# A selective-scan recurrence: one product in every second sequence goes from GpSimd to VectorE

### What does this kernel compute?

```python
def _mamba(x, W_in, conv_w, conv_b, W_x, W_dt, b_dt, A_log, D_skip, W_out):
    ...
    u = jax.nn.silu((xc + conv_b[:, None]).transpose(0, 2, 1))
    x_dbl = u @ W_x.T
    dt = jax.nn.softplus(x_dbl[..., :dt_rank] @ W_dt.T + b_dt)
    Bs = x_dbl[..., dt_rank:dt_rank + D_STATE]
    Cs = x_dbl[..., dt_rank + D_STATE:]
    A = -jnp.exp(A_log)
    def step(h, inp):
        dt_t, B_t, C_t, u_t = inp
        dA = jnp.exp(dt_t[..., None] * A)
        h = dA * h + (dt_t * u_t)[..., None] * B_t[:, None, :]
        return (h, jnp.einsum('bdn,bn->bd', h, C_t))
    ...
    y = ys.transpose(1, 0, 2) + u * D_skip
    return y * jax.nn.silu(z) @ W_out.T
```

### What does the change do?

The set of pooled units depends on the parity of the sequence. Sequences 0, 2, 4 and 6 keep units 1, 4, 6, 8, 10, 12 and 14; in sequences 1, 3, 5 and 7 the pooled units are 1, 4, 6, 9, 12 and 14. So units 8 and 10 are VectorE's there and unit 9 is GpSimd's, and units 7 and 8, and 10 and 11, stand next to each other as units of VectorE. The counts in the waits follow from the new sets.

```diff
-        POOLED = (1, 4, 6, 8, 10, 12, 14)
-        NP = len(POOLED)
+        POOLED = ((1, 4, 6, 8, 10, 12, 14), (1, 4, 6, 9, 12, 14))
...
-        bb = [sb(f"bb_{i}", [DI, L]) for i in range(2 if NP else 0)]
-        dbu = [sb(f"dbu_{i}", [DI, L]) for i in range(NDB if NP else 0)]
+        bb = [sb(f"bb_{i}", [DI, L]) for i in range(2)]
+        dbu = [sb(f"dbu_{i}", [DI, L]) for i in range(NDB)]
...
         def pooled(u):
-            return u % NS in POOLED
+            return u % NS in POOLED[u // NS % 2]
 
         def pool_count(u):
-            return NP * (u // NS) + sum(1 for n in POOLED if n < u % NS)
+            return sum(1 for v in range(u) if pooled(v))
...
             if s >= 2:
-                dve.wait_ge(pooled_done, NP * (s - 1))
+                dve.wait_ge(pooled_done, pool_count(NS * (s - 1)))
...
-                for i in range(2 if NP else 0):
-                    sp.wait_ge(bb_in[i], 16 * ((NP * (s - 1) + 1 - i) // 2))
+                for i in range(2):
+                    sp.wait_ge(bb_in[i], 16 * ((pool_count(NS * (s - 1)) + 1 - i) // 2))
```

### What does the profiler show before the change?

How to read it: one execution, slowest core, us unless ns; L and a number is a source line. 1 busy time by engine, 2 the same in 40 slices (tenths; PEclk the granted TensorE clock), 3 DMA queues, 4 the chain that set the end, 5 groups by cost and what they waited for, 6 DMA issues and landing times.

```text
span 748.4 us, 10687 instructions
## 1 busy us (share of the span) xinstructions
PE 606.9 (81%) x3591; PEld 253.4 (34%) x3591; DVE 571.0 (76%) x589; ACT 440.4 (59%) x662; POOL 471.2 (63%) x250
## 2 busy tenths in 40 slices
PE   4866786887886777876968888988888778999996
PEld 2311121221221222211212223345755235776761
DVE  4498998998998999999999999255564345666644
ACT  3987577578578578577676654444545225555541
POOL 7379999999999999999999999510002110000002
PEclk9998798899998998997898999999999899999999
DMA  4499676566666575666665763000000000000001
GB/s 98 99 291 317 203 251 236 194 256 236 222 229 229 209 262 199 250 244 217 233 236 198 254 229 133 1 1 1 1 12 1 4 19 1 2 1 1 2 1 60
DMA packets 33120, 105.43 MB, mean 141 GB/s; under 512 B 6934, under 2 KB 7455, under 8 KB 33055
## 3 DMA queue, kind: packets, MB, share of 16 engines
q1 hardware_dynamic: 31958, 103.94, 40.8%
q10 hardware_dynamic: 776, 0.55, 0.3%
q0 software_dynamic: 320, 0.13, 0.1%
HBM read 98.84 MB, written 2.10 MB: 135 GB/s over the span
## 4 chain that ended last, share of the span: by engine, by line
PE 43%; DVE 16%; issue 15%; POOL 14%; ACT 8%; DMA 2%; DVEq 0%; SPq 0%; POOLq 0%; ACTq 0%
DVE hh_all L1451 7%; POOL dbu L1761 7%; PE py L716 6%; PE py L229 6%; POOL hc L1750 6%; PE pb L198 6%; PE px L252 5%; DVE pb L1446 4%; PE pb L928 2%; PE pb L704 2%; PE px L743 1%; DMA cc<-scr 1%; PE px L681 1%; PE py L952 1%; PE px L242 1%
## 5 line engine op out<-in xcount | busy, mean ns | idle before, releaser
L1750 POOL TENSOR_TENSOR hc<-hh_all,cc 128x1024 f32<-128x1024 f32 x128 | 299.5, 2376 | 2.3 <-DVE hh_all L1451 1.3
L716 PE MATMUL py<-hc,w_cst 64*64 64x512 f32 x1024 | 156.5, 671 | 25.8 <-POOL hc L1750 17.5
L1451 DVE TENSOR_TENSOR_SCAN hh_all<-da,pb 128x1024 f32<-128x1024 f32 x72 | 164.6, 2286 | 2.5
L1764 POOL TENSOR_TENSOR yg<-w_xs 128x512 f32<-128x512 f32 x10 | 12.6, 1266 | 239.8 <-DVE w_xs L1586 150.2
L1451 DVE TENSOR_TENSOR_SCAN hh_all<-pb,dbu 128x1024 f32<-128x1024 f32 x56 | 127.6, 2279 | 17.1 <-POOL dbu L1761 13.7
L1761 POOL TENSOR_TENSOR dbu<-bb,dtu_all 128x1024 f32<-128x1024 f32 x56 | 133.1, 2377 | 0.0
L704 PE MATMUL pb<-bc,w_sel 128*128 128x512 bf16 x144 | 48.8, 424 | 64.6 <-DVE hh_all L1451 62.0
L1172 ACT ACTIVATE pb<-dt_all,w_aneg 128x1024 f32<-128x1024 f32 x56 | 62.6, 1117 | 58.6 <-DVE hh_all L1451 57.1
L1446 DVE TENSOR_TENSOR pb<-pb,dtu_all 128x1024 f32<-128x1024 f32 x72 | 87.5, 1215 | 1.8 <-DVE dtu_all L1432 0.2
L286 DVE TENSOR_REDUCE gate_all<-pb 128x1 f32<-128x1024 f32 (+7 forms) x64 | 60.4, 985 | 29.4 <-PE pb L198 14.7
L1172 ACT ACTIVATE da<-dt_all,w_aneg 128x1024 f32<-128x1024 f32 x72 | 80.5, 1137 | 0.5
(11 more groups left out here) (291 smaller groups left out, 947.5 us busy)
## 6 DMA issues: line engine op xcount, KB each, us to landing
cc<-scr SPq DMA_DIRECT2D x128, 512.0 KB, 4.3
bb<-scr SPq DMA_DIRECT2D x56, 512.0 KB, 4.8
w_xs<-hc SPq DMA_DIRECT2D x6, 256.0 KB, 4.6
w_xst<-in_x SPq DMA_DIRECT2D x2, 512.0 KB, 5.8
scr<-bcf SPq DMA_DIRECT2D x8, 128.0 KB, 4.3
w_xs<-dt_all SPq DMA_DIRECT2D x4, 256.0 KB, 6.7
w_xs<-dtu_all SPq DMA_DIRECT2D x4, 256.0 KB, 6.4
out<-yg SPq DMA_DIRECT2D x4, 256.0 KB, 3.1
```

The source lines that it names most:

```text
L716: last = nc.tensor.matmul(py[part(t), half(r)], ident[part(r), part(r)], hc[u % NHC][part(r), half(t)], start=(n == 0), stop=(n == NS - 1) ...
L1451: nc.vector.tensor_tensor_scan(hh[u % NHH][:, :], decay[:, :], drive[:, :], 0.0, ALU.mult, ALU.add).then_inc(scan_done, 1)
L1750: nc.gpsimd.tensor_tensor(hc[u % NHC][:, :], hh[u % NHH][:, :], cc[u % NCC][:, :], ALU.mult).then_inc(hc_done, 1)
```

### How fast was the old version?

| | before |
|---|---|
| median of 3 runs | 754.9 us (753.45 to 755.87) |
| profiled execution, its own time | 750.22 us |
| its span | 748.4 us |
| mean granted TensorE clock | 0.939 |
| TensorE busy | 606.9 us (81%) |
| VectorE busy | 571.0 us (76%) |
| GpSimd busy | 471.2 us (63%) |
| ScalarE busy | 440.4 us (59%) |

### What was predicted before the run?

GpSimd was taken to bound the recurrence. About 5 us from sequences 1, 3 and 5 plus 0.9 us from the last made about 6 us off 754.9 us: 749.2 us predicted, 80% range 745.5 to 753.5.

### Faster or slower?

The edit hardly moved the run time (-0.44%).

| | before | with the change |
|---|---|---|
| median | 752.77 us (750.14 to 758.34, 14 runs) | 749.00 us (747.46 to 756.13, 14 runs) |
| ratio, 95% interval | | 0.9956 (0.9935 to 0.9976) |
| profiled execution, its span | 748.4 us | 746.8 us |
| mean granted TensorE clock | 0.939 | 0.939 |
| VectorE busy | 571.0 us | 575.1 us |

The kernel became 0.44% faster, about 3.3 us (0.0044 x 752.8); the medians differ by 3.8 us. With 14 runs that kernel's median is 752.8 us, so 749.0 us meets the forecast time closer than the forecast gain.

The account below looks back on a forecast made before the run.

Parts of the forecast that it names:

- GpSimd bounds the recurrence: In two stretches of the recurrence GpSimd is never idle; four products fewer take 4 x 2.375 = 9.5 us off it.
- VectorE's wait for drives pays for the added multiply: VectorE's 1.21 us wait for GpSimd ahead of unit 8 of sequence 6 covers an added multiply of 1.215 us.
- About 5 us from sequences 1, 3 and 5: In the recurrence, most of 2.4 us saved in each of these sequences, VectorE following at 52.6 us against GpSimd's 52.3.
- The last sequence gains 0.9 us: VectorE also holds next-stage work there; its last scan ends 0.9 us before GpSimd's last product, so 0.9 us is counted.
- The way to the other side: VectorE, 93% busy, becomes the limit and makes GpSimd wait: 754.9 + 4.9 = 759.8 us; chance of slower 0.05.

### Why was the prediction right in direction, and too high in the gain?

In what follows a unit is one state of one sequence, 16 a sequence. In a pooled unit GpSimd makes the drive (dt*u*B); in the others, VectorE's own, VectorE makes it. In every unit VectorE then runs the scan, GpSimd multiplies it by C (its "product by C"), and TensorE adds it up.

**The main cause of the outcome.** In the recurrence GpSimd set the pace, one product every 2.31 us without idle. Four products less are 9.25 us. 3.9 us of them show between GpSimd's first product by C of sequence 1 and the last of all (367.73 to 363.83 us), and a timed ratio of 0.9956 (0.9935 to 0.9976). The other 5.3 us are given back: once it has less work, GpSimd catches up with the engines around it and waits, 2.40 us for VectorE's scans, 2.45 us for TensorE to free a buffer; the last 0.5 us are spread too thin to show as waits. The two halves of the change were measured apart: with GpSimd's four products cut to 64 of 1024 columns and VectorE as before, the kernel was at 0.9916 of its time (0.9889 to 0.9943) and the recurrence 5.75 us shorter; with four more passes of 1.21 us on VectorE and GpSimd as before, it was at 0.9989 (0.9965 to 1.0013) and the recurrence within 0.1 us.

**GpSimd bounds the recurrence: right.** The forecast took it from GpSimd busy in all of 39.0 and 38.0 us, and the run with only its products cut confirms it. The price of a product was taken as its record's length, 2.375 us; the time from start to start is 2.31 us, so the removed work was 9.25 and not 9.5 us. That error is small for the work removed, and not small for the comparison with VectorE below.

**VectorE's wait for drives pays for the added multiply: right where it was looked at, and not everywhere.** The forecast pointed to 1.21 us that VectorE waited for a drive ahead of unit 8 of sequence 6. With the change that unit has no such wait in the odd sequences, and VectorE runs through units 8 to 11 of sequence 3 without idle. VectorE's four more passes cost nothing as long as GpSimd kept its work. With GpSimd relieved they cost something: cutting the multiply of unit 8 out of the changed kernel shortened the recurrence by another 2.2 us (to 6.1 us less than before), for 4.0 us of work.

**"About 5 us from sequences 1, 3 and 5": this is the step that failed.** By the start of sequence 7 the gain was 2.9 us of the 6.9 removed until then: GpSimd had waited 2.45 us for TensorE and 1.26 us for VectorE. The forecast had no term for TensorE; that part is told further down. It is not the whole miss, as the kernel with four buffers between GpSimd and TensorE shows: no wait for TensorE was left there, and by the start of sequence 7 it had gained 4.0 us, since GpSimd then waited for VectorE instead.

For VectorE the forecast compared sums over a whole sequence, 52.6 us of VectorE against 52.3 us of GpSimd and over 2 us in hand in the others, and read from them that most would be kept. The sums were a little off: in sequence 3 after the change GpSimd took 50.9 us from its first product by C to that of the next sequence, and VectorE, idle time left out, took 51.6 us from scan to scan of the same two units. So in the odd sequences VectorE is the slower one, and it lives on a lead. That lead cannot be stored up in the even ones: GpSimd issues the drive of unit u+2 ahead of its product of unit u, so at a pooled unit VectorE has to wait for it. In all eight traces, from sequence 1 on, no scan ends more than 4.6 us ahead of GpSimd's product of it, two products of 2.31 us, and this most is reached at pooled units. Then, in units of its own, VectorE takes 3.45 us where GpSimd takes 2.31, and the lead shrinks by 1.1 us for each. That the order decides, and not the sum alone, was shown by moving the same exchange: with unit 14 passed to VectorE in place of units 8 and 10 (and with unit 9 left to it), units 13, 14, 15 and the next sequence's 0 are its own, GpSimd waits 2.19 us for scans in and behind sequence 1, VectorE waits 12.4 us for drives in the recurrence, and the kernel is as fast as before (ratio 1.0002, 0.9971 to 1.0033).

In the changed kernel the loss stands in even sequences too, which the forecast had counted as safe. There VectorE also gates the sequence before, between units 2 and 3. This is VectorE in units 2 to 4 of sequence 4, in the timeline after:

```profile
261.39 2.29 DVE L1450 TENSOR_TENSOR_SCAN hh_all<-da,pb 128x1024 f32<-128x1024 f32 x1
263.60 1.26 DVE L1459 TENSOR_TENSOR yg<-py,gate_all 128x512 f32<-128x512 f32 x2
264.78 1.22 DVE L1445 TENSOR_TENSOR pb<-pb,dtu_all 128x1024 f32<-128x1024 f32 x1
266.04 2.29 DVE L1450 TENSOR_TENSOR_SCAN hh_all<-da,pb 128x1024 f32<-128x1024 f32 x1
268.24 2.26 DVE L1450 TENSOR_TENSOR_SCAN hh_all<-pb,dbu 128x1024 f32<-128x1024 f32 x1
```

The first row is the scan of unit 2; the gating of the sequence before (1.26 us) and the multiply and scan of unit 3 follow without idle. The scan of unit 3 ends at 268.33 us, and GpSimd's product of unit 3 starts at 268.40, 0.45 us after it could have. In sequence 6 it is 0.81 us at the same unit.

**Sequence 1 gave nothing, by TensorE: not foreseen.** The two sums that were late there made GpSimd wait 1.33 and 0.82 us. TensorE had stood 2.97 us behind the logarithms for the next sequence and then ran at a granted clock of 0.50 for 5 us: 2.07 us for a pair of matmuls that took 1.12 us at clock 1.00 in sequence 3, where the wait ahead had been 3.08 us and GpSimd lost nothing. The traces of the runs separate the two. These are, for the odd sequences in which the next one is prepared, TensorE's idle time behind the logarithms, the time of the first pair of matmuls behind it, and GpSimd's wait for TensorE at unit 11, in us:

| kernel | sequence 1 | sequence 3 | sequence 5 |
|---|---|---|---|
| the change | 2.97, 2.07, 1.33 | 3.08, 1.12, none | 2.25, 2.08, 0.30 |
| the change, VectorE's multiply of unit 8 cut | 2.95, 1.12, none | 3.05, 1.13, none | 3.07, 2.07, 0.27 |
| unit 6 passed to VectorE in place of 8 and 10 | 0.28, 1.14, none | 1.41, 2.07, 0.47 | 1.50, 2.07, 0.53 |
| the change, four buffers | 2.96, 1.13, none | 2.31, 2.07, none | 2.23, 1.93, none |

With three buffers GpSimd waited at unit 11 in all five cases with the slow clock and in none of the four with the full one, whatever the idle time had been. With four buffers it did not wait in two cases with the slow clock. These cases point to the slow clock as what makes the sum late, and to a fourth buffer as enough to take it up; why the clock fell in one sequence and not in the other stays open. The wait at unit 14 is one of its own: with VectorE's multiply cut it was 0.81 us in sequence 1, though none stood at unit 11, and in both kernels the sum ahead of it took 1.99 us, at the slow clock. In the kernel before, the matmuls were slow in sequence 3 too (2.07 us), and GpSimd, with all its products to make, did not wait. The timed ratio of the kernel with four buffers, 0.9936 (0.9912 to 0.9961), cannot be told from the change's.

**The last sequence gains 0.9 us: right, measured 1.05 us** (2.85 to 3.90). VectorE is the limit there, with the next stage's work among its units; it runs from 435 us to its last scan without idle, and GpSimd's last product waits 0.64 us for that scan.

**The whole against the recurrence.** The two profiled spans differ by only 1.6 us, and not by 3.9: the recurrence began 1.0 us later in the profile after, and from GpSimd's last product to the end it took 281.6 us instead of 280.3. The change touches neither part. The timed difference of 3.3 us, over 14 runs each, agrees with the recurrence within its interval.

**The way to the other side**, VectorE as the limit with 4.9 us on top, did not come about as a whole: cutting its four multiplies brought 2.2 us, and the saving on GpSimd was larger. The step it was built on, that longer runs of VectorE's own units make GpSimd wait, did come about, with 2.40 us of waits.

**The time was met by luck.** 749.0 us against a forecast of 749.2 looks exact. The 754.9 us from which the forecast subtracted was 2.1 us above the median of 14 runs, and the gain of 5.7 us was 1.9 us above the 3.8 us between the medians; the two errors cancel.

The exchange rate itself is as the Trainium skill has it. "GPSIMD Engine Reference", in "Engine selection", puts GpSimd at about twice VectorE's time for elementwise work on two inputs; here it is 2.31 us against 1.215 us, 1.9 times, for the same 128x1024 product, with one of VectorE's operands in PSUM.

### What carries over to other kernels?

When work moves between two engines of a chain, do not compare their sums over a period: walk through the stretches in which the receiving engine is the slower one, and ask how far ahead it can be when they begin. A dependency that runs back (here a drive that the slower engine makes two units ahead) caps that lead, and slack behind it is lost. Spread the moved work so that no stretch uses up the lead; the same exchange gave 0.4% at one place and nothing at another.

### What did the runs show of the hardware?

- TensorE's granted clock after a wait: after 2.97 us of idle it was 0.50 (131 to 136 us), after 3.08 us it was 1.00 (238 to 243 us), with 3.25 us busy in the 9 us before in both cases. In other sequences matmuls at the slow clock followed idle times of 1.04 and 1.41 us, and matmuls at the full clock 2.95 us. The wait alone does not tell which level follows, and the slow one costs about 1 us for each pair of 128x512 fp32 matmuls (2.07 against 1.12).
- The records of GpSimd's products overlap: mean lengths were 2376 ns in one profile and 2352 in the other, and both start 2.31 us apart. On an engine that is never idle the distance of the starts is the price.
- The lead of VectorE over GpSimd never passed 4.6 us in eight traces, two of GpSimd's products, which is how far ahead the drives are made.
- A GpSimd product over 64 columns instead of 1024 costs 0.28 us from start to start; VectorE's multiply over 64 columns 0.208 us instead of 1.215.
